# The second maxima product of a double step moved behind the V or output unit

## What was changed

On TensorE the second maxima product of d = 5, 6 and 7 is issued behind the V unit (d = 5) or the O unit (d = 6, 7) instead of ahead of it. On VectorE the same two maxima calls are only written as a function; the order of its instructions stays. All semaphores and their counts stay.

```diff
+        def second_maxima(P, d):
+            N, u = maxima_at(P, d, 1)
+            if present(N):
+                max_scores(N, u)
+
         def pair(P):
             for d in range(JT):
                 N, u = maxima_at(P, d, 0)
...
                     scores(P, 2 * d)
                     scores(P, 2 * d + 1)
-                N, u = maxima_at(P, d, 1)
-                if present(N):
-                    max_scores(N, u)
+                if d < 5:
+                    second_maxima(P, d)
                 for kind, X, u in units_at(P, d):
                     if kind == "K":
                         project_kq(X, u)
...
                     if kind == "O" and present(P):
                         output_projection(X, u)
+                if d >= 5:
+                    second_maxima(P, d)
```

More of the change, by code:

```diff
@@ L882, in accumulate, with maxima @@
             nc.vector.tensor_tensor(t, ms[:, :], t, ALU.add).then_inc(ms_free, 1)
+        def maxima(P, d, second):
+            N, u = maxima_at(P, d, second)
+            if present(N):
+                row_maxima(N, u)
+                if u in (9 if N == 0 else 7, 15):
+                    max_columns(N, u // 15)
         def pair(P):
@@ L886, in pair @@
             for d in range(JT):
-                for second in range(2):
-                    N, u = maxima_at(P, d, second)
-                    if present(N):
-                        row_maxima(N, u)
-                        if u in (9 if N == 0 else 7, 15):
-                            max_columns(N, u // 15)
+                maxima(P, d, 0)
+                maxima(P, d, 1)
                 for kind, X, u in units_at(P, d):
```

## The computation

```python
qkv = layernorm(x) @ w_qkv                       # q, k, v in 16 heads of 64
qr, kr = rotate(q), rotate(k)
scores = jnp.einsum('bhid,bhjd->bhij', qr, kr) * HD ** -0.5
probs = jax.nn.softmax(scores, axis=-1)
out = jnp.einsum('bhij,bhjd->bhid', probs, v)    # heads put side by side again
x = x + out @ w_out + b_out
x = x + down(silu(gate(y)) * up(y))              # y = layernorm(x), all weights and inputs in FP4
```

## The kernel as it stood

| what | profiled before |
|---|---|
| time of the profiled execution | 1622.87 us |
| its span | 1621.1 us |
| busy share: TensorE, VectorE, ScalarE, GpSimd | 95%, 70%, 49%, 83% |
| share of the chain that ended last: PE, DVE, issue | 90%, 8%, 2% |
| maxima products (L1140): count, mean | 1008, 485 ns |
| scores products (L1087): count, mean of one kind | 1024, 390 to 392 ns |
| recorded waits of maxima products for VectorE | 3.8 us in 3 waits |
| d = 6 of one pair: reduction of the first maxima | begins 725.12, 1.23 us |
| same: second reduction | begins 726.95, 1.23 us |
| the first maxima product of the next double step | begins 730.05, 0.50 us |

### Profiler output for the unedited kernel

One profiled execution on the slowest core, in us unless ns is written; L12 is line 12 of the kernel. 1 busy time (PEld: TensorE's weight loads), 2 busy tenths in 40 slices (PEclk: granted clock), 3 DMA queues, 4 the chain that ended last, 5 costly groups with the idle time before them and its releaser, 6 DMA issues.

```text
span 1621.1 us, 24839 instructions
## 1 busy us (share of the span) xinstructions
PE 1538.8 (95%) x9257; PEld 787.8 (49%) x9257; DVE 1130.3 (70%) x1376; ACT 798.8 (49%) x1197; POOL 1351.4 (83%) x793
## 2 busy tenths in 40 slices
PE   3699999999999999999999999999999999998677
PEld 1345454544445554544554555544454454554355
DVE  4777776676767777776677677666677767763787
ACT  1255555654554565645555555554554555554222
POOL 4589899888888999988888889988888899975774
PEclk9899999999999999999999999999999999999798
DMA  4111111111111111111111111111111111100001
GB/s 130 44 28 47 47 39 47 47 42 40 35 47 39 42 47 47 39 47 47 42 28 47 47 34 47 47 39 47 47 42 37 37 47 34 42 17 22 7 14 33
DMA packets 69191, 67.04 MB, mean 41 GB/s; under 512 B 26512, under 2 KB 52432, under 8 KB 69072
## 3 DMA queue, kind: packets, MB, share of 16 engines
q1 hardware_dynamic: 69072, 65.46, 16.0%
HBM read 29.25 MB, written 2.62 MB: 20 GB/s over the span
## 4 chain that ended last, share of the span: by engine, by line
PE 90%; DVE 8%; issue 2%; ACT 0%; DMA 0%; DVEq 0%; ACTq 0%
PE po L1100 29%; PE st L1087 24%; PE mx L1140 13%; PE ms L1123 8%; PE ms L1166 4%; PE ms L1111 4%; PE ms L1157 4%; DVE negmax L845 1%; PE mx L1225 1%; PE ms L1148 1%; PE st L1225 1%; DVE probs L802 1%; DVE st L796 1%; DVE probs L992 0%; DVE sin_part L868 0%
## 5 line engine op out<-in xcount | busy, mean ns | idle before, releaser
L845 DVE TENSOR_REDUCE negmax<-mx 128x2 f32<-128x1024 f32 x504 | 616.3, 1223 | 407.6 <-PE mx L1140 407.5
L374 POOL TENSOR_TENSOR psum_keys<-psum_keys,probs 128x1024 f32<-128x1024 f32 x256 | 608.0, 2375 | 103.9 <-ACT probs L629 84.7
L629 ACT ACTIVATE probs<-st 128x1024 f32<-128x1024 f32 x512 | 496.6, 1022 | 248.8 <-PE st L1087 246.7
L1100 PE MATMUL po<-probs,v 128*64 128x512 f32 x2048 | 495.9, 605 | 0.0
L1140 PE MATMUL mx<-keys_hi,queries_hi 64*128 64x512 f32 x1008 | 246.7, 485 | 3.9 <-DVE negmax L845 3.8
L1100 PEld LDWEIGHTS po<-probs,v 128*64 128x64 f32 x2048 | 124.2, 136 | 255.5 <-issue 152.0
L1087 PE MATMUL st<-queries_hi,keys_lo 64*128 64x512 f32 x1024 | 203.3, 392 | 0.0
L1087 PE MATMUL st<-queries_lo,keys_hi 64*128 64x512 f32 x1024 | 202.7, 391 | 0.0
L1087 PE MATMUL st<-queries_hi,keys_hi 64*128 64x512 f32 x1024 | 202.2, 390 | 0.0
L1140 PEld LDWEIGHTS mx<-keys_hi,queries_hi 64*128 64x128 f32 x1008 | 94.4, 184 | 207.7 <-issue 117.1
L374 POOL TENSOR_TENSOR psum_keys<-probs 128x1024 f32<-128x1024 f32 x64 | 152.1, 2376 | 48.2 <-ACT probs L629 48.0
(11 more groups left out here) (158 smaller groups left out, 1600.2 us busy)
## 6 DMA issues: line engine op xcount, KB each, us to landing
kq<-sin_part SPq DMA_DIRECT2D x256, 128.0 KB, 2.3
rsum<-recips SPq DMA_DIRECT2D x128, 128.0 KB, 2.9
wqkv<-in_L_attn_w_qkv_dram SPq DMA_DIRECT2D x32, 192.0 KB, 2.8
resid<-in_L_attn_x_dram SPq DMA_DIRECT2D x4, 512.0 KB, 8.2
wout<-in_L_attn_w_out_dram SPq DMA_DIRECT2D x32, 64.0 KB, 2.6
out_dram<-resid SPq DMA_DIRECT2D x8, 256.0 KB, 2.3
sums<-sums_kept SPq DMA_DIRECT2D x64, 4.0 KB
spread<-sums SPq DMA_DIRECT2D x64, 4.0 KB, 1.6
```

The costliest lines, as they stand in the source:

```text
L374: nc.gpsimd.tensor_tensor(psum_keys[:, c], first, probs[:, (STEPS * P + i) % RING], ALU.add)\
L629: nc.scalar.activation(probs[:, step_n % RING], st[step_n % 2][:, :], ACT.Exp, scale=SCALE)\
L845: nc.vector.tensor_reduce(negmax[:, t // HALF, :, t % HALF, half], banks[:, :], AX.X, ALU.max, negate=True)\
L1100: last = mm(po[HD * a:HD * a + HD, :], v[:, P % 2, KEY_ORDER[jt], HD * a:HD * a + HD], probs[:, step_n % RING, a], start=(jt == 0), stop=( ...
```

## Expected

TensorE was taken to bound the time in mid-kernel. The exchange gains about nil, and the transpose's wait for the late add costs 3 to 6 us: 1625.5 us, range 1611 to 1631; chance of slower 0.45, faster 0.29.

## On the chip

The edit cost 0.56% of the run time.

The changed kernel takes 1631.5 us (median of five runs, 1630.0 to 1631.7) against 1622.1 us before (five runs as well): ratio 1.0056, 95% interval 1.0041 to 1.0071. It is 9.1 us slower (0.0056 x 1622.1). The profiled execution took 1631.7 us, its span is 1629.9 us, 8.8 us more than before.

The account below looks back on a forecast made before the run.

Parts of the forecast that it names:

- That the removed wait would bring nothing: TensorE, three double steps of a pair: the 0.20 us wait goes, two more product-shape changes cost it back; gain about nil.
- That a late add would hold the transpose: Transpose of the maxima waits for the later residual add and restarts: 0.1 to 0.2 us in 31 pairs, 3 to 6 us.
- that this wait was the whole sum: Whole kernel: the transpose's wait for the late add, 3 to 6 us, is the only loss counted; 1625.5 us.
- The strongest way to the other side: Scores hand over without delay, moved product short: 18 us back in some 92 double steps, less longer add waits; about 1613 us.

## Afterwards

### Why the prediction was right in its direction and wrong in its size

The kernel got 9.1 us slower, and the main cause is the order on VectorE. Moving the second maxima product behind the output unit makes VectorE's second reduction 1.07 us later (it began 1.95 instead of 0.88 us after the last scores product started); the residual add of that unit stands behind the reduction in VectorE's order and comes as much later; the transpose of the maxima on TensorE needs the bank that the add reads. With the products moved in all three double steps, but the add taken ahead of the second reduction, the kernel took 1622.3 us against 1622.6 us before; with that done at d = 6 alone, 1622.9 against 1622.5 us. Both keep the old order in the start of the kernel, ahead of any scores. The new order in that start alone cost 2.3 us at most, so if the two add up, 6.8 us or more of the measured 9.1 us belong to the late adds; no run has the late adds of both double steps with the old start.

- **That the removed wait would bring nothing: right.** The forecast was that the wait of 0.20 us in a double step would be paid back by two more changes between 64-row and 128-row products. From the last scores product to the products with V it took 1.85 us before and 1.84 us after, and with the product moved at d = 5 alone, where no add follows, the ratio was 1.0003 (0.9993 to 1.0012). The Trainium skill, in "TensorEngine Tiling (Array Packing)", Key Properties, says that a change of tiling mode drains TensorE. The trace agrees: 0.23 us between two 64-row products, 0.32 us from a 64-row to a 128-row product.
- **That a late add would hold the transpose: right.** The forecast was about 0.1 us of wait and up to 0.1 us for starting again, in 31 pairs, 3 to 6 us. The trace shows 1.99 instead of 1.87 us from the products with V to the transpose in 30 pairs, 30 x 0.12 = 3.6 us; the stretches of the timeline that hold these transposes grew by 3.0 us in all. The transpose started 0.06 us after the add had ended, where the forecast put 0.05 us; no run shows a cost of starting again beyond that. With this wait left and the add of d = 7 taken first, the kernel lost 0.20% (0.10% to 0.30%), 3.2 us.
- **The step that failed: that this wait was the whole sum.** 1625.5 us stood for 3.6 us of loss; it was 9.1 us, and 1631.5 us lay above the range of 1611 to 1631 us. The forecast followed the later reduction through one double step and stopped at the transpose. Three terms were missing. At the ends of pairs 13 and 21 the delays of d = 6 and d = 7 together made VectorE begin its constants of the FP4 rounding just behind the start of a GpSimd add, by 0.09 and 0.07 us; they took 2.59 and 2.60 instead of 1.22 us, and TensorE lost 1.24 and 1.21 us there. In six pairs the transpose of an FP4 tile behind d = 7 waited for the add too, about 0.1 us each; with the add of d = 6 taken first these waits stayed, and at 1622.9 against 1622.5 us the time shows nothing of them. And in the start of the kernel, ahead of any scores, the new order acts as well: the trace lost 2.4 us there. With the new order in the start alone the kernel was 0.04% slower, interval -0.05% to +0.14%, and the clock granted between 40 and 60 us differed between the profiled executions (0.84 of 2.4 GHz before, 0.50 after). At like clocks (0.50 against 0.51, and 0.55 in both) the first transpose comes 0.7 and 1.0 us later with the new order; how much of the 2.4 us is the order's stays open.
- **The strongest way to the other side, 18 us coming back: it didn't happen.** It asked that scores hand over to the unit with no delay and that the moved product be short; they hand over 0.09 us later than to another 64-row product, and the moved product took 0.50 us.

On the jumps of 1.2 us: the Trainium skill, in "SBUF — State Buffer", Who interferes with whom, says that VectorE in a two-port mode, which its tensor_scalar can take, and GpSimd lock each other out, and that the one that issues first holds the ports for its whole instruction. The trace agrees: in the changed kernel the operation began 0.09 us behind a GpSimd add and took 2.59 us, to 0.29 us past that add's end; with the residual add of d = 6 taken first it began 0.04 us ahead of a GpSimd add and took 0.38 us, and the GpSimd add 2.58 instead of 2.39 us. That the jumps came from this meeting was read in the traces; they were gone in both kernels in which only one of the residual adds came first, but no run changed GpSimd's work alone.

### What to carry to other kernels

When an instruction is moved later on one engine, look at what its consumer has queued behind it on the other. Here VectorE took its work in order: the residual add behind the later reduction moved as well, and began 1.6 us after its own input was ready. Move both queues in step: here the add ahead of the reduction cost nothing and took the loss away. And a wait that is filled with other work is a gain only if the new neighbours cost less than the wait did; here two more changes of the tile shape cost just the 0.20 us that the wait had cost.

### What was not expected of the hardware

- A part of the change alone was as slow as the whole. Moved at d = 6 alone the kernel lost 9.7 us, because the late work of VectorE then also held the second maxima product of d = 7 by about 0.2 us in each pair; with that product moved too, as in the full change, the unit hides this.
- The VectorE operation that computes the constants, on 128 x 512 elements, took 0.38, 1.22 or 2.59 us at the same place of the program, according to where in GpSimd's chain of adds it fell.
- The waits of 0.12 us at the transposes aren't recorded as idle time of TensorE. The waits of its weight loads show who was waited for, but not how much it cost: 28.0 us in 30 waits delayed the products by 3.6 us.
